# A gated linear-attention scan whose steps are joined across two head groups, with bookkeeping work moved between steps and engines

## The chip, the cores and the metric

One Trainium2 chip, all 8 cores. Each core computes one of the 8 batch items with the same program, and no core talks to another. The metric is the device time in microseconds (us) of the slowest core, as the median of the runs shown.

## What is computed

Per batch item, x is [4096, 1024] in float32:

```
xn   = layernorm(x)
q, k, v = xn @ W_q, xn @ W_k, xn @ W_v          # 16 heads of 64
aK   = sigmoid(xn @ Wg_K + bg_K); aC = sigmoid(xn @ Wg_C + bg_C)
for t in range(4096):                            # per head, states S_K, C, G of 64x64
    C0  = aC[:, None] * C
    G   = aK[:, None] * G + k[:, None] * (k @ C0)[None, :]
    S_K = aK[:, None] * aK[None, :] * S_K + k[:, None] * k[None, :]
    C   = C0 + q[:, None] * v[None, :]
    o   = q @ (S_K @ C - G)
y = x + o @ W_o + gelu(xn @ ternary(W1).T + b1) @ ternary(W2).T + b2
```

ternary(w) divides by the mean of |w|, rounds and clips to -1, 0, 1. FF is 4096.

## The kernel before, in words

**Two parts.** Part A (`tensor_a`, `scalar_a`, `vector_a`, `sync_a`, `gpsimd_a`) makes the scan, all projections and the ternary weights. Part B (the functions with `_b`) makes most of the feed-forward network with a Strassen-like scheme of seven products; the change doesn't touch its work, only the waits for its first banks.

**The scan.** The recurrence is computed in chunks of L = 128 tokens, CH = 32 of them, c = 0 to 31. The 16 heads of a chunk go in two groups g of 8 (n = 2c + g numbers the groups), as four pairs i times two halves q of the partitions. Each group has four steps:

- step A (L833): scores U (pU) and B (pB) from the scaled k and q; VectorE masks them into `U_sb` and `B_sb` (L1357).
- step B (L854): state S_K times Xs and then key products Kt times U into pT; VectorE multiplies by PR into `F_sb` (L1365).
- step C (L877): M from F into pU, W (state and values) into pB; VectorE masks M into `M_sb`, ScalarE turns W into `Wn_sb` (L1165).
- step D (L903): the output of the group in pT (state terms from `F_sb` and Xs, values times `M_sb`, `Wn_sb` times `U_sb`), which ScalarE copies to `attn`; and the three sums that renew the states, which VectorE adds and scales (`step_d`, L1354 on).

The eight steps of a chunk (s = 0 to 3 for g = 0, 4 to 7 for g = 1) are matmuls on 64-row or 64-column tiles of the array. Behind each step TensorE has a gap with dense units on the full array.

**The dense units.** `gap_units(c, CH)` (L39) writes out by hand which units stand in each of the 8 gaps: q, k (4 units for two chunks each), g (gates of chunk c + 1, two of K and two of C, each 512 columns), v, cum (cumulated gates, four of four small matmuls), col (one matmul that spreads the decay over the state's shape, from `R_sb`, which GpSimd makes at s = 4), wo (output projection of the chunk before) and f1 (first units of the feed-forward network, in the last two chunks). `Dense` numbers all units in order; unit i writes PSUM bank `pD[i % 3]` and so waits until unit i - 3 has been evicted (by ScalarE, or for col by VectorE's `decay`). ScalarE evicts in the same order, 512 columns each; a cum takes two exponentials, the second gate unit of a kind is followed by a softplus over 1024 columns.

**The bookkeeping.** `norm_steps` says at which step VectorE takes the layernorm statistics of chunk c + 4, ScalarE the root, and VectorE the normalization of chunk c + 3. `of_k`, `of_c` (VectorE) scale k and q by the gates for the next chunk, `decay` makes `SS`. `sum_slots` lists the steps at which ScalarE sums |w| of one of 64 tiles of W1 and W2 (L1145; chunks 1 to 12); VectorE's `thresholds` (L1381) follows at the end of chunk 12. `Tern` lays out the 64 tiles of chunks 13 to 28, one in two steps: VectorE scales and rounds (`to_int`, L1376), ScalarE takes the sign (`from_int`, L1149), SP issues the transposing DMA, VectorE combines fp8 tiles (`combine`, L1410), GpSimd's queue stores them. SP's queue issues, in program order, the loads, the transposes of Kt (`turn_kp`) and Zt (`turn_z`), and the loads of the finished W1 (`load_w1`, chunks 29 and 30).

**Each engine runs its list in order**, and waits on semaphores with what stands behind it.

## Time and profile before

| | |
|---|---|
| median of 3 runs | 1823.35 us (1822.33 to 1823.38) |
| the profiled execution | 1825.93 us; its slowest core's span 1824.3 us |
| spans of the 8 cores | 1815.0 to 1824.3 us |
| granted TensorE clock, mean of the cores | 0.995 to 0.998 of full speed |
| busy: PE, VectorE, ScalarE | 96%, 67%, 50% of the span |
| idle of ScalarE for tiles of W (sums) | 29.6 us, 17 times |

How to read it: times are from the first to the last instruction of the slowest core, core 4. An engine's "busy" is the time in which one of its instructions ran. PE is TensorE's matmul pipe, DVE VectorE, ACT ScalarE, POOL GpSimd, SP the queue that issues DMAs. Lnnn is a line of the kernel. `x8` behind a row says that 8 instructions alike are merged into it. A matmul's length holds its way through the array, so that neighbours overlap; a block's cost is the distance from its start to the start of the next. Some matmul records are missing from the trace.

### The profile page before, as it was taken

How to read it: one execution, taken by the hardware profiler on the slowest of the kernel's cores; microseconds unless marked ns; L12 is line 12 of the kernel's file. 1: busy time of each engine (PE TensorE's matmuls, PEld its weight loads, DVE VectorE, ACT ScalarE, POOL GpSimd, SP SyncE). 2: the span in 40 equal slices, each digit the busy share in tenths (PEclk: the TensorE clock that was granted, in tenths of full speed). 3: DMA queues.
4: the chain of work that ended last, by engine and by line, in shares of the span. 5: the costliest groups of instructions: out<-in, count | busy, mean ns of one | idle time of the engine just before them, and what ended most of it. 6: DMA issues, size and time to landing. Idle time of an engine off the chain costs nothing.

```text
span 1824.3 us, 45913 instructions; the slowest of 8 cores (1815.0 to 1824.3 us)
## 1 busy us (share of the span) xinstructions
PE 1754.0 (96%) x17221; PEld 1158.8 (64%) x17376; DVE 1223.9 (67%) x2008; ACT 921.2 (50%) x1768; POOL 92.1 (5%) x123
## 2 busy tenths in 40 slices
PE   3899999999999999999999999999999999999999
PEld 1566666666666666666666774848575766767584
DVE  2176756575788888888886547575757565666656
ACT  3446776767666676667675440615142332425160
POOL 1000000000011111111110000000000000000000
PEclk9999999999999999999999999999999999999999
DMA  9927646664586677775864632112131313030301
GB/s 177 173 88 199 164 128 167 181 160 131 146 187 162 183 171 185 160 186 168 175 161 133 224 122 82 59 43 97 41 99 35 105 36 105 30 110 24 115 2 64
DMA packets 208190, 227.11 MB, mean 124 GB/s; under 512 B 139204, under 2 KB 155748, under 8 KB 207080
## 3 DMA queue, kind: packets, MB, share of 16 engines
q1 hardware_dynamic: 196728, 196.37, 40.3%
q0 software_dynamic: 11248, 27.79, 6.8%
q8 instruction: 145, 2.38, 0.6%
q14 instruction: 69, 0.57, 0.1%
HBM read 157.01 MB, written 47.19 MB: 112 GB/s over the span
## 4 chain that ended last, share of the span: by engine, by line
PE 88%; DVE 4%; DMA 3%; issue 2%; ACT 1%; SPq 0%; DVEq 0%; ACTq 0%; POOLq 0%
PE pD L780 18%; PE pD L760 10%; PE pU L1046 8%; PE pU L1024 7%; PE pB L1046 6%; PE pB L1024 6%; PE pD L1046 5%; PE pD L1024 4%; PE pD L824 4%; PE pT L1046 3%; PE pT L1024 3%; DMA Kt<-IAKp 2%; PE pD L810 2%; PE pD L789 1%; DMA wgk_sb<-wgk 1%
## 5 line engine op out<-in xcount | busy, mean ns | idle before, releaser
L1113 ACT ACTIVATE e_scr<-pD 128x512 f32<-128x512 f32 x128 | 76.6, 599 | 125.4 <-PE pD L780 125.1
L1329 DVE TENSOR_TENSOR M_sb<-pU,consts_s 128x512 bf16<-128x512 f32 x128 | 82.4, 686 | 80.0 <-PE pU L882 79.9
L1230 ACT ACTIVATE cpx<-pU 128x512 f32<-128x512 f32 x38 | 22.7, 597 | 223.9 <-PE pU L1024 216.7
L780 PE MATMUL pD<-wgc_sb,xn_fm 128*128 128x512 bf16 x512 | 122.5, 382 | 5.9 <-ACT e_scr L1113 2.8
L780 PE MATMUL pD<-wgk_sb,xn_fm 128*128 128x512 bf16 x510 | 122.1, 382 | 2.3 <-issue 2.2
L760 PE MATMUL pD<-xn_fm,wq_sb 128*128 128x256 f16 x1024 | 119.9, 273 | 2.8 <-ACT Q_fm L1103 2.8
L780 PE MATMUL pD<-wv_sb,xn_fm 128*128 128x512 bf16 x467 | 116.8, 387 | 5.7 <-issue 4.2
L760 PE MATMUL pD<-xn_fm,wk_sb 128*128 128x256 f16 x1024 | 121.5, 275 | 0.0
L824 PE MATMUL pD<-wo_sb,attn 128*128 128x512 bf16 x478 | 113.4, 379 | 3.7 <-issue 2.9
L1046 PE MATMUL pB<-W2q,h_fm 128*128 128x512 fp8e4 x512 | 115.7, 379 | 0.0
L760 PEld LDWEIGHTS pD<-xn_fm,wk_sb 128*128 128x128 bf16 x1024 | 98.5, 99 | 17.8
L760 PEld LDWEIGHTS pD<-xn_fm,wq_sb 128*128 128x128 bf16 x1024 | 96.5, 98 | 16.2 <-issue 3.4
L1230 ACT ACTIVATE cpx<-pT 128x512 f32<-128x512 f32 x38 | 22.7, 597 | 154.7 <-PE pT L1046 125.4
L1360 DVE TENSOR_TENSOR sumst<-pU,SCG 128x256 f32<-128x256 f32 x64 | 27.2, 425 | 101.6 <-PE pB L940 101.6
L1329 DVE TENSOR_TENSOR U_sb<-pU,consts_s 128x512 bf16<-128x512 f32 x128 | 82.2, 683 | 11.3 <-PE pU L837 9.1
L1046 PEld LDWEIGHTS pB<-W2q,h_fm 128*128 128x128 f16 x512 | 50.1, 98 | 60.4
L780 PEld LDWEIGHTS pD<-wgk_sb,xn_fm 128*128 128x128 f16 x512 | 50.4, 98 | 57.7 <-issue 1.9
L1046 PE MATMUL pU<-W2q,hS 128*128 128x512 fp8e4 x384 | 86.8, 379 | 0.0
L1046 PE MATMUL pD<-W2q,hS 128*128 128x512 fp8e4 x384 | 86.8, 379 | 0.0
L780 PEld LDWEIGHTS pD<-wgc_sb,xn_fm 128*128 128x128 f16 x512 | 50.5, 99 | 56.3 <-issue 1.9
L1145 ACT ACTIVATE wstage<-wstage 128x1024 f32<-128x1024 f32 x64 | 68.5, 1070 | 29.7 <-DMA wstage<-w 29.6
L824 PEld LDWEIGHTS pD<-wo_sb,attn 128*128 128x128 bf16 x512 | 47.4, 98 | 54.6
(189 smaller groups left out, 3938.6 us busy)
## 6 DMA issues: line engine op xcount, KB each, us to landing
wstage<-w SPq DMA_DIRECT2D x96, 512.0 KB, 4.5
wstage<-w SPq DMA_DIRECT2D x64, 256.0 KB, 3.3
xB_sb<-x SPq DMA_DIRECT2D x32, 512.0 KB, 4.8
y<-xB_sb SPq DMA_DIRECT2D x32, 512.0 KB, 5.2
x_sb<-x SPq DMA_DIRECT2D x30, 512.0 KB, 5.0
ypart<-out_sb SPq DMA_DIRECT2D x32, 256.0 KB, 2.7
yp_sb<-ypart SPq DMA_DIRECT2D x32, 256.0 KB, 2.6
xnpart<-xn_fm SPq DMA_DIRECT2D x14, 512.0 KB, 5.7
```

What stands on the lines that cost most here:

```text
L760: mm = e.matmul(out[:, 256 * b:256 * (b + 1)], w[:, D * k + 128 * j:D * k + 128 * (j + 1)], xn_fm[cc % 2][:, 256 * k:256 * (k + 1)], start ...
L780: mm = e.matmul(out[:, :], xn_fm[(cc // 2) % 2][:, at:at + 128], W[n][:, D * k + 512 * h:D * k + 512 * (h + 1)], start=(kind == "v" and k ...
L789: mm = e.matmul(out[:, 128 * j:128 * (j + 1)], soft(g, cc)[:, 512 * h + 128 * j:512 * h + 128 * (j + 1)], maski, start=(j == 0), stop=(j = ...
L810: mm = e.matmul(out[:, 256 * b:256 * (b + 1)], lhs, rhs, start=(b == 0 and k == 0), stop=(b == 1 and k == 7), skip_group_check=True)
L824: mm = e.matmul(out[:, :], attn[cc % 2][:, 128 * k:128 * (k + 1)], W["wo"][:, D * k + 512 * h:D * k + 512 * (h + 1)], start=(k == 0), stop ...
L1024: mm = e.matmul(bank(g, q)[:, 256 * b:256 * (b + 1)], w1_piece(g[2] + b, q, k), moving[q][:, 256 * k:256 * (k + 1)], start=(q in (1, 6, 7) ...
L1046: mm = e.matmul(bank(g, q)[:, :], left(q, j, w), W2q[q][:, HB * w:HB * (w + 1)], start=(q in (1, 6, 7) and w == 0), stop=(w == 15), skip_g ...
L1113: e.activation(e_scr[:, 512 * h:512 * (h + 1)], src[:, :], AF.Exp, scale=-1.0).then_inc(s_ev, 1)
L1145: e.activation(wstage[i % 2][:, :], wstage[i % 2][:, :], AF.Abs, accum_out=accm[:, i:i + 1]).then_inc(s_abs, 1)
L1230: e.activation(cpx[n % 2][:, :], sets[n % 2][0][:, :], AF.Copy).then_inc(s_cpx, 1)
L1329: return e.tensor_tensor(four(dst, 128), four(src[:, :], 128), mask[:, None, :].to_broadcast([128, 4, 128]), ALU.mult)
L1360: e.tensor_tensor(sumst[:, 0:256], pU[0][:, 0:256], SCG[:, at:at + 256], ALU.add).then_inc(s_SC, 1)
```

## The change

The four steps of a group become two, 0 and 2. Step 0 of group n issues the scores of n and then `turn_over(n - 1)`: D's output terms of group n - 1 interleaved with B of group n, and the state sums of n - 1. Step 2 is C. Steps 1 and 3 have no scan work, only their gap. The output `o` goes into a bank of the dense rotation (a unit `("o", n)`) instead of pT; `U_sb` has two copies and `attn` three half-size ones; `R_sb` lies in `M_sb`. The state sums lie in pU[0] and pU[1], so that two additions of 256 and 512 columns do for three of 256. The units of the gaps, statistics, sums, combinations, `decay`, `turn_kp`, `turn_z` and `load_w1` stand at other steps. The rounding (`to_int`) goes from VectorE's tensor_scalar to ScalarE's Identity with scale and bias operands. V of chunk 0 is made ahead of the scan. In chunk 31 two f1 units and both wo units stand behind the last `turn_over`.

```diff
@@ gap_units @@
+    ck, cc = cum
     if c % 2 == 0:
-        gaps = [gk, gc + cum[0][0:1], [v[0], cum[0][1]], [v[1], cum[1][0]], wo + cum[1][1:2],
-                q[0:2] + col, q[2:3], q[3:4]]
+        gaps = [gk, wo[0:1], [gc[0], ck[0]], [gc[1], ck[1]], [v[0], cc[0]], [v[1], wo[1], cc[1]] + col,
+                q[0:2], q[2:4]]
     else:
-        gaps = [gk, k[0:2], [cum[0][0], gc[0]], [gc[1], k[2], cum[0][1]], [k[3], cum[1][0]],
-                [v[0], cum[1][1]], [v[1], wo[0]] + col, wo[1:2]]
+        gaps = [gk, k[0:1], [gc[0], ck[0]], [gc[1], ck[1], k[1]], k[2:4], [cc[0], cc[1]] + col,
+                [v[0], wo[0]], [v[1], wo[1]]]
 
     if c == 0:
-        w = [("v", 0, 0), ("v", 0, 1)]
-        gaps = [[w[0], cum[0][0]], [w[1], cum[0][1]], [v[0], cum[1][0]], [v[1], cum[1][1]],
-                q[0:1], q[1:2] + col, q[2:3], q[3:4]]
+        gaps = [[v[0], ck[0]], [ck[1]], [cc[0], v[1]], [cc[1]], [], col, q[0:2], q[2:4]]
     elif c == 1:
...
+        gaps = [[k[0], ck[0]], [k[1]], [k[2], ck[1]], [k[3]], [v[0], cc[0]], [cc[1]] + col,
+                [v[1], wo[0]], [wo[1]]]
     elif c == 2:
...
+        gaps = [[v[0], ck[0]], [wo[0]], [ck[1], v[1]], [cc[0]], [wo[1], cc[1]], col, q[0:2], q[2:4]]
...
     if c == CH - 2:
-        return [[u for u in g if there(u)] for g in gaps[:5]] + [ffn[0:2] + col, ffn[2:3], ffn[3:5]]
+        return [[u for u in g if there(u)] for g in gaps[:6]] + [ffn[0:2], ffn[2:4]]
     if c == CH - 1:
-        return [ffn[5:7], ffn[7:9], ffn[9:11], ffn[11:13], ffn[13:15], ffn[15:16], wo[0:1], wo[1:2]]
+        return [ffn[4:6], ffn[6:7], ffn[7:9], ffn[9:10], ffn[10:12], ffn[12:13], wo + ffn[13:14], []]
...
+def last_units(CH):
+
+    return fill_units()[14:16] + [("wo", CH - 1, 0), ("wo", CH - 1, 1)]
@@ first_units @@
-    return out + [("col", 0)]
+    return out + [("v", 0, 0), ("v", 0, 1), ("col", 0)]
@@ norm_steps, sum_slots, Tern @@
+    st, rs, no = {5: c + 4}, {7: c + 4}, {0: c + 3} if c else {}
...
-             for s in ((), (3, 5, 7), (1, 2, 3, 5, 6, 7))[min(c, 2)]]
-    where = [(c, s) for c, s in where if c % 6 < 5 or s not in (3, 5)]
+             for s in ((), (4, 5, 7), (0, 2, 4, 5, 6, 7))[min(c, 2)]]
...
-        at = ({0: (0,), 1: (1, 2), 4: (3,)}, {1: (0, 1), 2: (2,), 3: (3,)})[c % 2]
+        at = {1: (0,), 3: (1, 2), 7: (3,)}
@@ sync_a @@
-                        if c == CH - 3 and s in (2, 3, 4, 5):
+                        if c == CH - 3 and s in (4, 5, 6, 7):
...
-                        if c == CH - 2 and s in (3, 4, 5, 6):
+                        if c == CH - 2 and s in (4, 5, 6, 7):
...
                         if c % 2 == 0:
-                            if s == 3 and c + 1 < CH:
+                            if s == 4 and c + 1 < CH:
                                 turn_kp(c + 1)
-                            if s == 5 and c + 1 < CH:
+                            if s == 6 and c + 1 < CH:
                                 turn_z(c + 1)
@@ tensor_a @@
+                def turn_over(n):
+
+                    o = dense_bank(dense.at[("o", n)]) if n >= 0 else None
+                    if n >= 0:
+                        of_state(n, o)
+                    if n + 1 < NG:
+                        of_state_next(n + 1)
+                    if n >= 0:
+                        of_values(n, o)
+                    if n + 1 < NG:
+                        of_keys(n + 1)
+                    if n >= 0:
+                        state_terms(n)
...
-                        (step_a, step_b, step_c, step_d)[s % 4](c, s // 4)
+                        n = 2 * c + s // 4
+                        if s % 4 == 0:
+                            scores(n)
+                            if n > 0:
+                                turn_over(n - 1)
+                        elif s % 4 == 2:
+                            weights_of_values(n)
                         for u in gaps[s]:
                             piece(u)
+                        if s == 0 and n == 0:
+                            turn_over(-1)
@@ scalar_a @@
+                def to_int(i):
+                    w = wstage[i % 2][:, :]
+                    e.wait_ge(q_ld[i % 2], loaded(i))
+                    if i == 0:
+                        e.wait_ge(s_thr, 1)
+                    e.activation(w, w, AF.Identity, scale=colst[:, i // 32:i // 32 + 1],
+                                 bias=cbias[:, 3:4]).then_inc(s_int, 1)
...
+                        if s % 4 == 0 and n > 0:
+                            evict(("o", n - 1))
+                        elif s % 4 == 2:
                             step_c(n)
                         for u in gaps[s]:
                             evict(u)
                             if u[0] == "g" and u[3] == 1:
...
+                                softplus(u)
                         if (c, s) in sum_at:
                             sums(sum_at[(c, s)])
+                        if tern.rounded(c, s) is not None:
+                            to_int(tern.rounded(c, s))
                         if tern.signed(c, s) is not None:
                             from_int(tern.signed(c, s))
@@ vector_a @@
                     e.wait_ge(s_ST, n + 1)
-                    e.tensor_tensor(sumst[:, 0:256], pU[0][:, 0:256], SCG[:, at:at + 256],
+                    e.tensor_tensor(sumst[:, 512:768], pU[1][:, 0:256], SCG[:, at + 512:at + 768],
+                                    ALU.add).then_inc(s_Gst, 1)
+                    e.tensor_tensor(sumst[:, 0:512], pU[0][:, :], SCG[:, at:at + 512],
                                     ALU.add).then_inc(s_SC, 1)
...
+                        n = 2 * c + s // 4
+                        if s % 4 == 0:
+                            step_a(c, s // 4)
+                            step_b(c, s // 4)
+                            if n > 0:
+                                step_d((n - 1) // 2, (n - 1) % 2)
+                        elif s % 4 == 2:
+                            if s == 6 and nxt:
+                                decay(c + 1)
+                            step_c(c, s // 4)
+                        if s in no_at:
+                            norm(no_at[s])
                         if s in st_at:
                             stats(st_at[s])
...
+                        if nxt:
+                            if s == 4 + c % 2:
                                 of_k(c + 1)
...
+                            elif s == 6:
                                 of_c(c + 1)
```

The waits that go with it: the scores wait for the masked M and for `Wn_sb` of the group before; step 2 waits for F and for the two additions of state sums; the products of the keys in `of_keys` wait for the transposed Kt and for both halves of the masked U, as they did in step B.

## Rows read from the trace of the kernel before

**Rows 1.** The page, section 1: busy us (share of the span) and instructions.
```profile
PE 1754.0 (96%) x17221; PEld 1158.8 (64%) x17376; DVE 1223.9 (67%) x2008; ACT 921.2 (50%) x1768; POOL 92.1 (5%) x123
```

**Rows 2.** Chain that ended last, in order of time: start us, us, what.
```profile
62.37 1.73 PE pD L780 x8
...
229.56 3.60 PE pD L760 x32
...
412.46 3.60 PE pD L760 x32
...
971.39 3.60 PE pD L760 x32
```

**Rows 3.** Timeline of PE: start us, us, engine, line, operation, out<-in, shapes, count.
```profile
213.87 0.41 PE L862 MATMUL pT<-Xs,SCG 64*64 64x128 bf16 x8
214.21 0.41 PE L871 MATMUL pT<-U_sb,Kt 128*64 128x128 bf16 x8
...
221.72 0.39 PE L923 MATMUL pT<-U_sb,Wn_sb 128*64 128x128 bf16 x8
...
222.42 1.92 PE L760 MATMUL pD<-xn_fm,wq_sb 128*128 128x256 f16 x16
...
251.40 0.25 PE L908 MATMUL pT<-F_sb,SCG 64*64 64x128 bf16 x2
...
251.97 0.41 PE L916 MATMUL pT<-M_sb,V_tm 128*64 128x128 bf16 x8
252.22 0.39 PE L923 MATMUL pT<-U_sb,Wn_sb 128*64 128x128 bf16 x8
...
254.75 0.40 PE L837 MATMUL pU<-Xs,IAKp 64*128 64x128 bf16 x8
254.99 0.39 PE L848 MATMUL pB<-ERKn,IRZ 64*128 64x128 bf16 x8
```

**Rows 4.** Timeline of DVE, same columns.
```profile
255.26 1.29 DVE L1329 TENSOR_TENSOR U_sb<-pU,consts_s 128x512 bf16<-128x512 f32 x2
...
473.97 1.29 DVE L1329 TENSOR_TENSOR U_sb<-pU,consts_s 128x512 bf16<-128x512 f32 x2 [0.17 <-DVE colst L1405]
...
765.58 1.55 DVE L1299 TENSOR_TENSOR IAKp<-K_fm,IAKp 128x1024 bf16<-128x1024 bf16 x1
```

**Rows 5.** Timeline of PE where it waited; in brackets idle us and releaser.
```profile
31.63 0.61 PE L744 MATMUL pD<-consts_s,xn_tm 128*128 128x128 bf16 x8
32.74 0.38 PE L776 MATMUL pD<-bias,consts_s 128*128 128x512 bf16 x1 [0.50 <-ACT e_scr L1113]
...
91.51 0.64 PE L871 MATMUL pT<-U_sb,Kt 128*64 128x128 bf16 x8 [3.29 <-DMA Kt<-IAKp]
...
475.41 0.41 PE L871 MATMUL pT<-U_sb,Kt 128*64 128x128 bf16 x8 [2.32 <-DVE U_sb L1329]
...
1004.01 0.41 PE L871 MATMUL pT<-U_sb,Kt 128*64 128x128 bf16 x8 [2.48 <-DMA Kt<-IAKp]
1004.58 2.79 PE L780 MATMUL pD<-wgc_sb,xn_fm 128*128 128x512 bf16 x8 [0.16 <-issue]
```

**Rows 6.** Groups by line and shape: busy us, mean ns | idle before.
```profile
L1379 DVE TENSOR_SCALAR wstage<-wstage,colst 128x1024 f32<-128x1024 f32 x64 | 47.9, 749 | 0.8 <-DMA wstage<-w 0.8
...
L1145 ACT ACTIVATE wstage<-wstage 128x1024 f32<-128x1024 f32 x64 | 68.5, 1070 | 29.7 <-DMA wstage<-w 29.6
...
L1161 ACT ACTIVATE early<-wstage,cbias 128x512 fp8e4<-128x512 f32 x64 | 50.0, 837 | 0.0
...
L1154 ACT ACTIVATE early<-wstage,cbias 128x1024 fp8e4<-128x1024 f32 x32 | 44.2, 1382 | 0.0
...
L1132 ACT ACTIVATE spK<-e_scr,cbias 128x1024 bf16<-128x1024 f32 x29 | 33.3, 1148 | 2.7
```

**Rows 7.** Timeline of ACT, two queued evictions.
```profile
765.89 0.60 ACT L1120 ACTIVATE ERKn<-pD 128x512 bf16<-128x512 f32 x1
766.37 0.61 ACT L1122 ACTIVATE IRZ<-pD 128x512 bf16<-128x512 f32 x1
```

More of the change, by code:

```diff
@@ L105, in __init__ @@
         for c in range(CH):
-            for g in gap_units(c, CH):
+            for s, g in enumerate(gap_units(c, CH)):
+                if s % 4 == 0 and 2 * c + s // 4 > 0:
+                    self.order.append(("o", 2 * c + s // 4 - 1))
                 self.order += g
-        self.order += [("wo", CH - 1, 0), ("wo", CH - 1, 1)]
+        self.order += [("o", 2 * CH - 1)] + last_units(CH)
         self.at = {u: i for i, u in enumerate(self.order)}
@@ L315, in build @@
             Zt = [sbA("Zt%d" % i, [128, D], BF16) for i in range(2)]
-            U_sb = sbA("U_sb", [128, 2 * 512], BF16)
+            U_sb = [sbA("U_sb%d" % i, [128, 2 * 512], BF16) for i in range(2)]
             B_sb = sbA("B_sb", [128, 2 * 512], BF16)
@@ L326, in build @@
             ERst = [sbA("ERst%d" % i, [128, 8], F32) for i in range(2)]
-            attn = [sbA("attn%d" % i, [128, D], BF16) for i in range(2)]
+            attn = [sbA("attn%d" % i, [128, 512], BF16) for i in range(3)]
             out_sb = sbA("out_sb", [128, D], BF16)
@@ L685, in spread @@
                     if c > 0:
[L686 to L687 removed]
+                        e.wait_ge(s_dense, dense.at[("o", 2 * c - 2)] + 1)
+                    e.tensor_tensor(four(R_sb, 64), idst[:, None, :].to_broadcast([128, 8, 64]),
                                     last(EA).unsqueeze(2).to_broadcast([128, 8, 64]),
@@ L728, in tensor_a, with dense_bank @@
             def tensor_a(e):
-                def piece(u):
-                    kind, cc = u[0], u[1]
-                    i = dense.at[u]
-                    out = pD[i % 3]
+                def dense_bank(i):
                     if i >= 3:
@@ L738, in piece @@
                             e.wait_ge(s_ev, dense.ev[b])
+                    return pD[i % 3]
+                def piece(u):
+                    kind, cc = u[0], u[1]
+                    i = dense.at[u]
+                    out = dense_bank(i)
                     if kind == "tp":
@@ L815, in piece @@
                         e.wait_ge(s_R, cc + 1)
-                        e.matmul(out[:, :], bones, R_sb[:, :], start=True, stop=True,
+                        e.matmul(out[:, :], bones, R_sb, start=True, stop=True,
                                  skip_group_check=True).then_inc(s_dense, 1)
@@ L823, in piece @@
                         for k in range(8):
-                            mm = e.matmul(out[:, :], attn[cc % 2][:, 128 * k:128 * (k + 1)],
+                            a = attn[(2 * cc + k // 4) % 3]
+                            mm = e.matmul(out[:, :], a[:, 128 * (k % 4):128 * (k % 4 + 1)],
                                           W["wo"][:, D * k + 512 * h:D * k + 512 * (h + 1)],
@@ L852, in step_a, with of_state, of_state_next @@
                     mm.then_inc(s_B, 1)
-                def step_b(c, g):
-                    n = 2 * c + g
+                def of_state(n, o):
+                    c, g = divmod(n, 2)
+                    for i in range(4):
+                        for q in range(2):
+                            to = o[64 * q:64 * (q + 1), 128 * i:128 * (i + 1)]
+                            e.matmul(to, state(4 * g + i, q, 1), half(F_sb, q, i), start=(i == 0),
+                                     stop=False, tile_position=(64 * q, 64 * q), skip_group_check=True)
+                            e.matmul(to, state(4 * g + i, q, 2), half(Xs[c % 2], q, 4 * g + i), start=False,
+                                     stop=False, tile_position=(64 * q, 64 * q), skip_group_check=True)
+                def of_state_next(n):
+                    c, g = divmod(n, 2)
                     if n > 0:
-                        e.wait_ge(s_Oe, n)
+                        e.wait_ge(s_F, n)
                     if c > 0:
@@ L1191, in scalar_a @@
                         softplus(u)
-                late = None
                 for c in range(CH):
```

215 lines of the change are left out of this document (81 added, 134 removed).

## The prediction

> **What bounds the kernel now.** I read the page first: TensorE (PE) is busy 96% of the span, VectorE 67%, ScalarE 50% [rows 1]. So a change pays only where it takes time out of TensorE's own stream, or fills one of its few holes. The change lies in the scan (32 chunks of 128 tokens, two groups of heads each, some 91 to 1067 us); what follows is the same code. Then I read the chain that ended last, in order of time: the q and k units stand in it at fixed distances. Chunk 5's stands at 229.56 and chunk 11's at 412.46, three pairs of 60.97 us; chunk 29's at 971.39, nine pairs of 62.10 us after that [rows 2]. Such a row also gives the lengths of the dense units: q or k 1.76 (3.60 for two, less the change at the end), V or W_o 1.73 (as at 62.37), a gate 1.95 with its bias matmul. These nine hold the thresholds (end of chunk 12) and the rounding of W1 and W2 (chunks 13 to 28).
>
> Next, TensorE's timeline, block by block. The reader is to see starts, not lengths, for blocks overlap. Eight 64-row matmuls take 0.24 us to the next block if that has the same tile shape (254.75 to 254.99), but 0.34 us if the shape changes (213.87 to 214.21) [rows 3]. A change of tile shape costs 0.10 us. A gap of 0.16 us called "issue" ahead of seven matmuls is no idle time: the eighth record is missing.
>
> **Switches saved.** Before, a group's scan work is cut by four dense gaps. Step A has two changes of shape, B three, C two, D three: ten. Afterwards step 0 joins A, D of the group before and B: into 64x128, to 64x64, to 128x64, out; four. Step 2 is C: two. So four changes fall away, 0.4 us a group, 25.6 us over 64 groups. The matmuls stay the same in number and size: no other gain is in the blocks.
>
> **The new wait inside step 0.** Joined, the block from the scores' first matmul to the key products (which need the masked U) lasts, by starts, 0.24 + 0.34 (scores) + 0.46 (16 matmuls of D, 0.57 less a change) + 0.34 + 0.25 + 0.24 = 1.87 us [rows 3]. The mask starts 0.51 us after the scores (255.26 against 254.75) and takes 1.29; TensorE follows 0.15 later (473.97 + 1.29 = 475.26, then 475.41) [rows 4, 5]. That is 1.95 us: a wait of 0.1 us if VectorE is idle when the scores end. Before, two dense units hid it. Bounds: 0, and 1.2 us if one long VectorE operation stands ahead. I add up VectorE's queue by the mask's 0.6 us for 512 columns [rows 4], an estimate: four masks 2.4, F 0.6, state sums 2.0, statistics 1.55, terms of k 1.35 and of c 2.1, combinations 1.1 each. It is free 1 to 2 us ahead of each step 0, since the rounding left it (64 x 0.75 us [rows 6]). So 0.1. A whole step 0 is then 1.87 + 0.1 + 0.1 (in) + 0.70 (221.72 to 222.42) = 2.77 us. Net gain per group 0.3, per pair of chunks 1.2 us: a pair without other waits is 59.75 us.
>
> **The new waits for banks.** Dense units rotate over three PSUM banks, so each waits for ScalarE to have evicted the third unit back. The price of such a wait has a clean row: the unit that ends at 31.63 frees its bank for the one at 32.74, 1.11 us later, though only two short units lie between; TensorE stood for 0.50 us [rows 5]. Evictions last 0.60 us and start 0.48 apart when queued [rows 7].
> - Odd chunks, steps 4 and 5 are now k2, k3, cum, cum, col. col takes k3's bank; the two cums cover 0.43 us of 1.11: wait 0.68.
> - Behind k3's eviction ScalarE has the sum of weights (1.07 + a read, 1.04 in all) or the rounding, then two exponentials for each cum. V's first unit takes the first cum's bank: 0.3 + 0.48 + 1.04 + 0.48 + 0.75 = 3.05 us after k3's end, where TensorE wants it 0.43 + 0.68 + 0.30 + 0.79 = 2.2 after it: 0.9 in the stage of sums, 1.0 in the stage of rounding.
> - Even chunks of the rounding stage. From the second gate unit's eviction ScalarE is never idle: softplus (0.69 + 1.06), rounding, wo, the sign (1.28 to 1.46), Wn, gate, cum, rounding, gate, softplus, cum, sign, and only then o. That is 12.4 (W1) to 12.75 us (W2) to the bank's release, from 6.96 us after the chunk's start (2.77 + 3.9 + 0.3); V's second unit wants o's bank at 18.2 (two steps 0, one C of 0.79, four gates, W_o, V, three cums of 0.22). Wait 1.15 (W1), 1.5 (W2).
> - Odd chunks of the rounding stage, k1 behind the first cum: 0.35 to 0.55.
>
> The rounding on ScalarE has no row. Lower bound 1.07 us (128x1024 without operands per partition), upper 1.38 (W1's sign form; W2's takes two of 0.84); softplus, with one such operand, takes 1.15 [rows 6]. The rounding has two, so I take 1.25, at a pace of 1.1: one 0.1 step more. VectorE does it in 0.75. The Trainium skill says the same against this part (ScalarE: Activation LUTs, Rules for kernel authors: use VectorE for `add` and `mul`). By that page's cost formula an operation with two operands per partition would be an estimated 1.23 us.
>
> Pair in the stage of sums: 59.75 + 0.68 + 0.9 = 61.3 (before 60.97), of which the even chunk is 29.85 and the odd 31.45. Pair in the stage of rounding: 62.9 (W1), 63.45 (W2), mean 63.2 (before 62.10; a wait of q's eviction for IRZ that is in there goes).
>
> **The ledger.**
> - Chunks 0 to 4. Before, from 91.51 (key products, waiting 3.29 us for the transposed Kt [rows 5]) to 229.56 less the 5.3 us by which chunk 5 starts ahead of its k unit (0.6 scores, 3.9 gates, 0.8 step B): 132.75 us. Afterwards two more V units stand ahead of that wait. Chunk 0 behind it: 9.7 us for step 0's rest, cums, V and step 4 (part at the lower clock), 2 us waiting for F and the state sums (no dense unit is left in gap 4), then C, four q units and 0.85 for their eviction: 20.7. Chunks 1 and 2, 23.4 and 23.2 (col waits 0.7 in chunk 1, q 0.7 in chunk 2); chunk 3, 31.45; chunk 4, 29.85. Sum 128.6: -4.1.
> - Chunks 5 to 10: three pairs of 61.3 for 60.97: +1.0.
> - Chunks 11 to 28: before 558.93 us [rows 2], with 2.32 us of TensorE waiting for the mask behind the threshold work (475.41) [rows 5]. That work came late because the last sums did. The last sum now has slot 0 of chunk 12, and VectorE does the thresholds under q units: no wait. Afterwards 31.45 + 29.85 + 31.9 + 31.0 (chunks 11 to 14, the first of W1 still without a full ScalarE queue) + 7 x 63.2 = 566.6: +7.7.
> - Chunks 29 to 31 and the end: Kt of chunk 30 stood behind four loads of W1 and cost 2.48 us, and I take 1.6 of slow matmuls behind it (eight in 2.79 us [rows 5], usually 1.73 and the overlap; the next unit less); now two loads stand ahead, I leave 0.4. Two pairs' worth of switches -1.2; the last turn over stands alone, +1.6; chunk 29 even. Sum -3.3.
>
> Total -4.1 + 1.0 + 7.7 - 3.3 = **+1.3 us**. The profiled execution took 1825.93 us, 2.6 more than the median of 1823.35; I add the difference to the median: 1824.7. A measurement of this kernel can tell about 0.2% (3.65 us) from no change, so the forecast is no change.
>
> Moved at no cost: statistics to step 5 and norm to step 0 (VectorE has slack there, 0.7 us late at worst in odd chunks, and nothing waits within 4 us); o through pD instead of pT (the same eviction); the state sums in two additions instead of three. On SP's queue the transposes of Kt stand at steps 4 and 5, loads of weights behind them: a sum's tile may come late.
>
> **The rivals.**
> - *The banks don't bind* (0.25, all faster). If ScalarE runs 1 us ahead of my account, only 0.1 us a group and the 0.68 remain. For: ScalarE is 50% busy. Against: the 1.11 us row. Price: the 0.9, 1.0, 1.15 to 1.5 and 0.35 to 0.55 go, 4 us in sums and 20 in rounding: about 1800; half of it 1812.
> - *VectorE late at the scores* (0.17, slower). Place: the key products in step 0, which wait for both U masks with everything of TensorE behind. It decides once VectorE is still in an operation 0.5 us after the scores start; 0.6 us late in the 32 groups of rounding costs 19 us less what bank waits absorb, about 8: 1836. Against: my sum leaves it idle there. For: GpSimd makes R at that time now, and an operation of VectorE that normally takes 0.68 us took 1.55 beside R (765.58) [rows 4]. The Trainium skill narrows that (SBUF — State Buffer, Who interferes with whom): only VectorE operations with two SBUF inputs wait for GpSimd's reads. By that page masks and F, which read PSUM, would go on, and this rival would lose its cause; no row here has R beside a mask.
> - *Late tiles on ScalarE* (0.10). Sums at steps 4 to 7, their loads queued behind turn_kp: one wait of 1 to 1.5 us an even chunk of sums, +5: 1830.
> - *Nothing but order* (0.05): the joined blocks still pay their ten changes, and the waits cover them: 1823.
>
> **Numbers.** The ledger itself gets 0.43, with 1819 to 1831 as its own range (0.04 faster, 0.26 same, 0.13 slower). With the rivals: faster 0.04 + 0.25 + 0.02 = 0.31; same 0.26 + 0.05 + 0.04 = 0.35; slower 0.13 + 0.17 + 0.04 = 0.34. The range reaches down to half of the first rival and up to the second.
>
> **What would show it.** Step 0 as one run of 64-row and 128x64 matmuls, 2.6 to 2.8 us long, with about 0.1 us before the key products. TensorE waiting for ScalarE: for K_fm ahead of col, for ERKn or IRZ ahead of V, for o (attn) ahead of V's second unit in even chunks. Pairs of 61.3 and 62.9 to 63.5 us. The rounding at 1.25 us. No wait behind the threshold. I am wrong if the pairs of the rounding stage fall below 61 us, or if VectorE is the one waited for.

## The result, and the profile after

The changed kernel takes 1839.1 us in the median of 4 runs (1837.17 to 1839.98), the kernel before 1823.4 in 4 runs beside it (1822.33 to 1824.93): ratio 1.0083, 95% interval 1.0069 to 1.0096. The forecast was no change, 1824.7 us, with a range of 1810 to 1837 (its text reaches down to half of the first rival, 1812, and up to the second, 1836). It is slower by 15.7 us, above the range. Medians here and below are over all executions, some of which ran at a lower granted clock on a part of the cores and took longer; the ratios and their intervals leave those out.

In the profiled execution the 8 cores' spans are 1828.1 to 1838.5 us, 1832.6 in the mean; before, 1819.6. So 13.0 of the 15.7 us are in the mean of the cores. Core 4, which was the slowest before and carried the forecast's sum, is longer by 7.2 us alone (1831.5 against 1824.3).

The page of the kernel after, section 1 (against [rows 1]), core 2:

```profile
PE 1747.6 (95%) x17265; PEld 1164.5 (63%) x17376; DVE 1164.5 (63%) x1881; ACT 990.1 (54%) x1832; POOL 86.2 (5%) x123
```

What TensorE waited for, core 2: us in total, times, the longest.

```profile
PE pU L953 <- ACT K_fm L1137: 12.0, 14, 0.9
PE pD L781 <- ACT IRZ L1156: 9.7, 13, 0.8
...
PE pD L781 <- ACT attn L1129: 8.5, 10, 1.3
...
PE pT L905 <- DMA Kt<-IAKp: 6.3, 2, 3.7
PE pD L761 <- ACT Q_fm L1137: 5.7, 4, 4.4
```

The first three are waits for dense banks, of units that in the kernel before don't wait for them. `K_fm` ahead of L953 is the wait of col (L817) for the fourth k unit's bank; col's own record is often missing from the trace, and the wait then stands at step 2 behind it. `IRZ` is V's first unit behind the first cum, `attn` V's second unit behind o. The 0.9 ahead of L953 holds col's own unrecorded time: where the record is there the wait is 0.5 (e1 below). VectorE's masks (`U_sb`) are not in the list at all.

The chain that ended last, core 2, against [rows 2]: one k pair in each even-odd pair of chunks.

```profile
305.89 3.60 PE pD L761 x32
...
429.52 3.60 PE pD L761 x32
...
554.11 3.61 PE pD L761 x32
...
933.56 3.60 PE pD L761 x32
```

Two pairs of the stage of sums take 61.8 us each (123.63 / 2; 60.97 before), six of the stage of rounding 63.24 (379.45 / 6; before, 62.10 was the mean of nine with the threshold's chunks, and 61.82, 432.8 / 7, is that of the rounding alone). Step 0 and the even chunk's waits, PE's timeline against [rows 3, 5]:

```profile
581.15 0.40 PE L839 MATMUL pU<-Xs,IAKp 64*128 64x128 bf16 x8
581.39 0.39 PE L850 MATMUL pB<-ERKn,IRZ 64*128 64x128 bf16 x8
...
583.10 0.41 PE L905 MATMUL pT<-U_sb,Kt 128*64 128x128 bf16 x8
...
839.97 1.89 PE L781 MATMUL pD<-wv_sb,xn_fm 128*128 128x512 bf16 x8 [1.34 <-ACT attn L1129]
```

From the scores to the key products 1.95 us. ScalarE's timeline beside the first three rows shows what is ahead of o's eviction (`attn`); nothing in it waits. The last row above is of a later even chunk with the same list: there o's eviction starts at 839.24, takes 0.59, and TensorE goes on 0.14 us behind it.

```profile
581.06 1.27 ACT L1187 ACTIVATE wstage<-wstage,cbias,colst 128x1024 f32<-128x1024 f32 x1
582.19 0.63 ACT L1147 ACTIVATE e_scr<-pD 128x512 f32<-128x512 f32 x1
582.91 1.15 ACT L1166 ACTIVATE spC<-e_scr,cbias 128x1024 bf16<-128x1024 f32 x1
583.97 0.58 ACT L1154 ACTIVATE EA<-pD 128x512 bf16<-128x512 f32 x1
584.44 0.59 ACT L1156 ACTIVATE IAKp<-pD 128x512 bf16<-128x512 f32 x1
584.92 1.38 ACT L1196 ACTIVATE early<-wstage,cbias 128x1024 fp8e4<-128x1024 f32 x1
586.19 0.59 ACT L1129 ACTIVATE attn<-pD 128x512 bf16<-128x512 f32 x1
```

**Where the time went, by stages.** I read, on all 8 cores of each run, the start of the first scores of chunks 0, 2, 3, 4, 12, 14, 28 to 31 and of part B; the table has the means, in us. "Start" is all that is ahead of chunk 2.

| kernel | start | c 2 | c 3 | c 4-11 | c 12, 13 | c 14-27 | c 28, 29 | c 30 | c 31 |
|---|---|---|---|---|---|---|---|---|---|
| before | 137.6 | 24.4 | 30.5 | 244.0 | 63.5 | 432.8 | 61.1 | 34.1 | 34.0 |
| after | 134.3 | 28.1 | 31.8 | 246.5 | 61.7 | 442.8 | 62.0 | 31.1 | 36.7 |
| e1 rounding on VectorE | 134.9 | 28.2 | 31.7 | 246.8 | 60.5 | 425.2 | 60.7 | 30.6 | 36.6 |
| e2 k unit between | 134.6 | 28.4 | 30.4 | 242.3 | 60.4 | 433.4 | 61.3 | 31.0 | 36.7 |
| e3 both | 135.1 | 27.7 | 30.4 | 241.6 | 59.8 | 419.8 | 60.0 | 30.9 | 37.0 |
| e4 Kt at step 5 | 134.4 | 23.4 | 32.5 | 245.7 | 61.7 | 442.3 | 62.0 | 31.1 | 37.6 |
| e5 all three | 134.6 | 23.5 | 31.1 | 240.5 | 59.8 | 419.7 | 60.0 | 31.0 | 36.6 |
| e7 split step 0 | 135.4 | 30.0 | 30.8 | 247.2 | 61.8 | 429.8 | 61.4 | 30.9 | 37.3 |
| e8 sign behind o | 134.6 | 27.9 | 30.5 | 241.8 | 60.4 | 430.4 | 60.9 | 30.7 | 36.8 |
| before, rounding on ScalarE | 137.7 | 24.4 | 30.5 | 243.9 | 63.2 | 428.7 | 61.1 | 33.1 | 34.2 |

The 13.0 us of all cores are +10.0 in chunks 14 to 27, +2.5 in chunks 4 to 11, +3.7 in chunk 2, -3.3 at the start, -1.8 in chunks 12 and 13, and +1.9 in what is left (chunks 3 and 28 to 31). In the last of these one f1 unit, 1.8 us, went from chunk 30 to chunk 31, so that their -3.0 and +2.7 are to be read together.

### The profile page after: what moved, and what is told of

The parts are those of the page before. It is cut to its first block, busy times and chain, and to the rows that moved or that the text cites. A ratio compares the mean times of both kernels' runs of the same rounds, so it can differ in the third digit from the quotient of the medians.

```text
span 1838.5 us, 46085 instructions; the slowest of 8 cores (1828.1 to 1838.5 us)
## 1 busy us (share of the span) xinstructions
PE 1747.6 (95%) x17265; PEld 1164.5 (63%) x17376; DVE 1164.5 (63%) x1881; ACT 990.1 (54%) x1832; POOL 86.2 (5%) x123
## 4 chain that ended last, share of the span: by engine, by line
PE 89%; DMA 4%; ACT 3%; issue 3%; DVE 0%; SPq 0%; ACTq 0%; DVEq 0%; POOLq 0%
PE pD L781 17%; PE pD L761 11%; PE pU L1078 8%; PE pU L1056 7%; PE pB L1078 6%; PE pB L1056 6%; PE pD L826 5%; PE pD L1078 5%; PE pD L1056 4%; PE pT L1078 3%; PE pT L1056 3%; PE pD L811 2%; DMA Kt<-IAKp 1%; DMA wgk_sb<-wgk 1%; PE pT L905 1%
## 5 line engine op out<-in xcount | busy, mean ns | idle before, releaser
L781 PE MATMUL pD<-wgk_sb,xn_fm 128*128 128x512 bf16 x510 | 126.3, 392 | 4.5 <-issue 4.1
L826 PE MATMUL pD<-wo_sb,attn 128*128 128x512 bf16 x494 | 119.0, 379 | 1.2 <-issue 0.3
L781 PEld LDWEIGHTS pD<-wv_sb,xn_fm 128*128 128x128 f16 x512 | 46.9, 98 | 69.9 <-issue 20.4
L1078 PEld LDWEIGHTS pB<-W2q,h_fm 128*128 128x128 f16 x512 | 50.1, 98 | 60.4
L1179 ACT ACTIVATE wstage<-wstage 128x1024 f32<-128x1024 f32 x64 | 67.9, 1060 | 31.3 <-DMA wstage<-w 31.1
```

What stands on the lines that cost most here:

```text
L781: mm = e.matmul(out[:, :], xn_fm[(cc // 2) % 2][:, at:at + 128], W[n][:, D * k + 512 * h:D * k + 512 * (h + 1)], start=(kind == "v" and k ...
L826: mm = e.matmul(out[:, :], a[:, 128 * (k % 4):128 * (k % 4 + 1)], W["wo"][:, D * k + 512 * h:D * k + 512 * (h + 1)], start=(k == 0), stop= ...
L1078: mm = e.matmul(bank(g, q)[:, :], left(q, j, w), W2q[q][:, HB * w:HB * (w + 1)], start=(q in (1, 6, 7) and w == 0), stop=(w == 15), skip_g ...
L1179: e.activation(wstage[i % 2][:, :], wstage[i % 2][:, :], AF.Abs, accum_out=accm[:, i:i + 1]).then_inc(s_abs, 1)
```

## The experiments

Each stands beside runs of the kernel before on the same chip, with medians of 1822.9 to 1824.7 us; a ratio is to those.

**e1: the rounding back on VectorE.**

```diff
@@ scalar_a @@
-                        if tern.rounded(c, s) is not None:
-                            to_int(tern.rounded(c, s))
@@ vector_a, weights @@
+                    if tern.rounded(c, s) is not None:
+                        to_int(tern.rounded(c, s))
```

> The changed kernel with one thing undone: the rounding is on VectorE again, at the same steps. Theory (ScalarE's queue holds the banks): the waits for o ahead of V's second unit (1.15 to 1.5 us), for the first cum ahead of k's second unit (0.35 to 0.55) and the rounding's part of the wait ahead of V's first unit (1.0) go, and the 0.68 of col behind the fourth k unit stays; a pair of the rounding stage falls from 63.2 to 60.4 us and the kernel, over eight pairs, by 20 us or so to 1818. Rival (VectorE is what makes the new step 0 late, the banks only take the wait over): VectorE has 0.75 us more a step now, TensorE waits for the masks ahead of the key products, the pairs stay within 0.5 us of 63.2 and the time within 4 us of 1839.

Measured: 1818.0 us, ratio to before 0.9965 (0.9951 to 0.998). A rounding pair takes 60.75 us (425.2 / 7). TensorE's waits between 500 and 930 us on core 4, against the same window of the kernel after, below it:

```profile
PE pD L817 <- ACT K_fm L1137: 3.5, 7, 0.5
```

```profile
PE pD L781 <- ACT attn L1129: 7.0, 7, 1.3
PE pU L953 <- ACT K_fm L1137: 5.4, 6, 1.0
PE pD L781 <- ACT IRZ L1156: 4.5, 6, 0.8
...
PE pD L761 <- ACT IAKp L1156: 1.1, 4, 0.3
```

o, the exponentials and k1 are gone, col is left. VectorE took the work back without one wait for a mask: that rival is out.

**e2: the fourth k unit between the cums.** Odd chunks, steps 4 and 5:

```diff
-        ... k[2:4], [cc[0], cc[1]] + col,
+        ... [k[2], cc[0]], [k[3], cc[1]] + col,
```

> The changed kernel with two units of the odd chunks in another order: steps 4 and 5 are k, cum, k, cum, col where they were k, k, cum, cum, col. Theory (banks): col now takes the first cum's bank and V's first unit the fourth k unit's, both 2 us and more back, so the 0.68 and the 0.9 to 1.0 us go; a pair of the sums stage falls from 61.5 to about 60, one of the rounding stage from 63.2 to 61.6 (the fourth k unit now takes o's bank, which may cost some tenths where ScalarE is late), in all 16 to 20 us: about 1821. Rival (ScalarE's work is the limit in the odd chunk, not the order of the banks): the wait moves to the next unit, the fourth k unit behind o, the pairs lose less than 0.5 us and the time stays above 1834.

Measured: 1821.5 us, ratio 0.9989 (0.9978 to 0.9999), 17.6 us below the change by the medians. A rounding pair takes 61.92 us. The waits for `K_fm` ahead of col and for `IRZ` are gone; left on core 4 in the same window:

```profile
PE pD L781 <- ACT attn L1129: 7.8, 7, 1.3
PE pD L781 <- ACT K_fm L1137: 1.6, 7, 0.2
PE pD L761 <- ACT IAKp L1156: 1.1, 4, 0.3
```

**e3: both edits.**

> Both edits at once. Theory: no wait for a bank is left but some in chunks 0 to 3; a pair of either stage is 59.75 us plus some tenths (the matmuls' 60.95 of before less four shape changes of 0.1 us a group, plus the 0.1 us wait for the mask), so 7 pairs of rounding 3.4 us and 4 pairs of sums 1.6 us shorter, with the ends about 1807; faster than the kernel before by 0.9%. Rival (the joined blocks save nothing, the bank waits were in their place): pairs of 60.9 and more, as before, and about 1816 to 1823.

Measured: 1804.8 us, ratio 0.9895 (0.9877 to 0.9912). Between 500 and 990 us core 4 has one listed wait, of 0.5 us and without a releaser. A rounding pair takes 59.97 us, chunks 12 and 13 together 59.79 on all 8 cores within 0.01. The ledger's pair without other waits was 59.75.

**e4: Kt's transpose at step 5 of even chunks.**

```diff
@@ sync_a, even chunks @@
-                            if s == 4 and c + 1 < CH:
+                            if s == 5 and c + 1 < CH:
                                 turn_kp(c + 1)
```

> The changed kernel with one DMA moved on SP's queue: in even chunks the transpose of Kt for the next chunk is issued at step 5 where it was step 4, behind the load of the next weight tile and not ahead of it. Theory (the load stands behind a transpose that waits for VectorE's product, and ScalarE and then q's evictions stand behind the tile): the wait of 4.9 us for a tile in chunk 2 goes, chunk 2 takes 24 to 25 us on all cores where it takes 26 to 29, the time falls by 3 to 5 us to about 1835; the rounding stage is the same. Rival (chunk 2 is long because its own units wait, with ScalarE busy): chunk 2 stays over 27 us and the time within 2 us of 1839.

Measured: 1833.5 us, ratio 1.0051 (1.0035 to 1.0067). Chunk 2 takes 23.2 to 24.0 us, the rounding stage is as it was. What stood in chunk 2 of the kernel after, core 2, first SP's queue, then ScalarE, then TensorE:

```profile
SPq L478 <- DVE IAKp L1331: 6.9, 1, 6.9
```

```profile
158.50 1.06 ACT L1179 ACTIVATE wstage<-wstage 128x1024 f32<-128x1024 f32 x1 [5.83 <-DMA wstage<-w]
```

```profile
160.83 2.88 PE L761 MATMUL pD<-xn_fm,wq_sb 128*128 128x256 f16 x16 [4.39 <-ACT Q_fm L1137]
```

SP waited 6.9 us for VectorE's scaled keys with two loads of weight tiles behind, ScalarE 5.8 us for the tile with the evictions of q behind, TensorE 4.4 us for a bank. Chunk 3 is 0.7 us longer without it: a part of the wait was passed on.

**e5: the three edits.**

> Three edits at once: rounding on VectorE, the k unit between the cums, Kt's transpose at step 5 of even chunks. Theory (each edit takes away a wait of its own): the 4.5 us of chunk 2 come on top of 1804.8, so about 1800.5; chunk 2 at 23.2 us, pairs of rounding 60.0. Rival (chunk 2's stall only hides a later wait, as chunk 3 was 0.7 us longer where it was gone): within 2 us of 1804.8.

Measured: 1801.2 us, ratio 0.987 (0.9855 to 0.9885).

**e6 and e9: the loads of W1 at other steps.** On top of the three edits; e6 has all eight at step 7 of chunks 29 and 30, e9 the first four at steps 0 to 3 of chunk 30:

```diff
@@ e6 @@
-                        if c == CH - 3 and s in (4, 5, 6, 7):
+                        if c == CH - 3 and s == 7:
...
+                            for m in range(4):
+                                load_w1(e, 0, m)
@@ e9 @@
-                        if c == CH - 3 and s in (4, 5, 6, 7):
+                        if c == CH - 2 and s in (0, 1, 2, 3):
```

> The three edits, and the eight loads of the finished W1 all at step 7 of chunks 29 and 30, behind the transposes of Kt and Zt on SP's queue, where they stood between them from step 4 on. Theory (what is left of the wait for Kt of chunk 30, 0 to 2.6 us by core, is the loads issued ahead of the transpose): chunk 30 takes 29.9 us on all cores, where it took 29.9 to 34.6, and the slowest core, which is the one with the longest such wait, is 2 to 3 us sooner: about 1798. Rival (other DMAs of the chip delay the transpose, whatever stands ahead of it on the queue): chunk 30 still varies by over 2 us between cores and the time is that of the three edits within 1.5 us. A third way: the loads land too late for the first unit of the feed-forward network in chunk 30, which then waits, and the time is above 1802.

> The three edits (1801.2 us), and the four loads of the first half of W1 at steps 0 to 3 of chunk 30 where they were at steps 4 to 7 of chunk 29. Theory (four loads together stand ahead of the store of W_o's output, and spread ones ahead of the transposes; nothing of the scan is queued behind them in those steps): no wait for Kt of chunk 30 or for out_sb, chunk 30 at 29.9 to 30.5 us on all cores, and the time 1 to 3 us lower, about 1799. Rival (DMAs are what is scarce there, whoever issues them): the first unit of the feed-forward network or Kt of chunk 31 waits instead, chunks 30 and 31 together stay at 67.6 us and the time at 1801 or above.

Both missed. e6: 1807.1 us, ratio 0.9914 (0.9888 to 0.9939), chunk 30 at 32.5 to 36.4 us. No core waits for Kt there, and each has a new wait of 2.5 to 4.5 us, for a bank whose eviction needs the buffer that the store of W_o's output still holds; that the store is late for the four loads of 896 KB ahead of it fits, and wasn't tested apart. The slowest core's:

```profile
PE pD L777 <- ACT out_sb L1161: 4.2, 1, 4.2
```

e9: 1801.2 us, ratio 0.9882 (0.986 to 0.9905); chunk 30 falls to 30.6 us in the mean (31.0 with the three edits) and chunk 31 rises to 38.0 (36.6). The rival held by the time, with the two chunks at 68.6 us where it had 67.6, but not by the place: no core waits for Kt of chunk 31 or at the first f1 unit, and six have a gap of 0.6 to 2.5 us at a later f1 unit of chunk 31, for which the profile shows no releaser. That wait stays open.

**e7: two more shape changes in step 0.** The first unit of the gap stands between the key products and the state sums (base e3):

```diff
                     if n + 1 < NG:
                         of_keys(n + 1)
+                    for u in between:
+                        piece(u)
                     if n >= 0:
                         state_terms(n)
```

> The kernel with the first two edits (1804.8 us), and in each step 0 the first unit of the gap stands inside the joined block, between the key products and the state sums, which have the same tile shape: two more changes of shape in 62 groups and no other work. Theory (a change of tile shape costs 0.10 us, which is where the joined steps gain): 62 x 0.2 = 12.4 us more, pairs of rounding 60.8, about 1817. Rival (the 0.10 us read between blocks overlaps with something and isn't paid in the whole): under 4 us more, below 1809.

Measured: 1830.2 us, ratio 1.003 (1.002 to 1.004), about 25 more than e3, twice what was expected. Chunk 29, which has no tiles of W, shows the price alone: 30.36 against 29.91 us, 0.45 for four changes, so 0.11 us each. In the rounding stage a pair takes 61.39 for 59.97, 1.42 us more where the changes make 0.8. The rest is a wait that e3 doesn't have:

```profile
634.66 0.41 PE L905 MATMUL pT<-U_sb,Kt 128*64 128x128 bf16 x8 [0.67 <-DVE U_sb L1361]
```

The state sums come later, VectorE does everything behind them later, and is still busy as the next scores end. This is the rival "VectorE late at the scores", brought about by the edit and not foreseen. In the changed kernel VectorE is idle for 1.6 us or more ahead of each first mask between 500 and 930 us (all cores), with the rounding back on it, in e3, for 0.3 us at the least: there the rival is near.

**The rounding on ScalarE in the kernel before, and nothing else.** The same `to_int` as in the change, at the same steps.

> The kernel before with one part of the change alone: the rounding on ScalarE. Theory (the price is ScalarE's queue, 1.25 us more in every second step, and not the new order of the units): TensorE waits for evictions here too, 1 to 3 us a pair over eight pairs; about 1838, between 1831 and 1848. Rival (the order of the old gaps has the slack, and only with the joined steps is the queue too long): under 0.5 us a pair, the time within 4 us of the kernel before.

Measured: 1820.8 us, ratio 0.998 (0.997 to 0.9991). The theory is out; the rival has the place of the slack right, but foresaw no gain, and it is 4 us faster. A rounding pair takes 61.24 us for 61.82. The kernel before has waits here, first TensorE's and then ScalarE's (core 4, 500 to 930 us):

```profile
PE pD L760 <- ACT Q_fm L1103: 2.8, 7, 0.4
```

```profile
ACT Q_fm L1103 <- DVE IRZ L1309: 24.6, 7, 3.7
```

q's eviction waits for VectorE's product of the old q, and TensorE for the bank. With the rounding off VectorE both lines are gone, and with them two shorter waits of TensorE of 1.1 and 0.6 us: together 4.5 us in seven pairs, 0.64 a pair, which fits the 0.58. Busy time of each engine from 640 to 920 us (PE, PEld, DVE, ACT, POOL, clock, DMA share, GB/s), first this kernel on its slowest core, then the changed one:

```profile
640.00:920.00 280.00, 279.76 (x3424) 180.70 (x3422) 220.92 (x387) 229.29 (x373) 37.79 (x55) 1.00 0.71 175
```

```profile
640.00:920.00 280.00, 263.84 (x3295) 175.04 (x3323) 209.16 (x357) 224.47 (x363) 35.14 (x53) 1.00 0.67 172
```

ScalarE is busy 82% here, 80% in the changed kernel. With more on ScalarE, TensorE has no listed wait between 500 and 930 us (core 4). So it is not ScalarE's load by itself that costs; it is what is queued ahead of an eviction that somebody waits for.

**e8: the sign behind o.** Base e2. On ScalarE, the sign of steps 3 and 7 goes behind the eviction of o:

```diff
                         if s % 4 == 0 and n > 0:
                             evict(("o", n - 1))
+                            if held is not None:
+                                from_int(held)
+                            held = None
```

> The changed kernel with the k unit between the cums (1821.5 us, rounding on ScalarE), and on ScalarE the sign of steps 3 and 7 stands behind the eviction of o and not ahead of it: no work is taken away from ScalarE, only the order changes. Theory (V's second unit waits 1.3 us for o's bank in each even chunk because the sign, 1.3 to 1.5 us, stands ahead of that eviction): the wait goes, pairs of rounding fall from 61.9 to 60.6 or less, the time by 9 us or so to 1812. Rival (ScalarE has too much work in that stretch in any order): the wait moves to a later unit, and the time stays above 1818.

Measured: 1818.1 us, ratio 0.9963 (0.9949 to 0.9977), 3.5 less than e2 where 9 were expected; a rounding pair 61.48 us. The wait for `attn` is gone, and another stands two units on:

```profile
PE pD L817 <- ACT V_tm L1140: 3.1, 7, 0.5
```

Half theory, half rival: the order decides which unit waits, but the even chunk keeps a part of the wait in this order too.

**e11 and e14: the even chunk in the old order.** Base e2, rounding on ScalarE. e11 takes the whole list of before, e14 leaves q in gaps 6 and 7:

```diff
-        gaps = [gk, wo[0:1], [gc[0], ck[0]], [gc[1], ck[1]], [v[0], cc[0]], [v[1], wo[1], cc[1]] + col,
-                q[0:2], q[2:4]]
@@ e11 @@
+        gaps = [gk, gc + ck[0:1], [v[0], ck[1]], [v[1], cc[0]], wo + cc[1:2],
+                q[0:2] + col, q[2:3], q[3:4]]
@@ e14 @@
+        gaps = [gk, gc + ck[0:1], [v[0], ck[1]], [v[1], cc[0]], [wo[0], cc[1]], wo[1:2] + col,
+                q[0:2], q[2:4]]
```

> The changed kernel with the k unit between the cums (1821.5 us, rounding on ScalarE, 61.9 us a pair), and the units of the even chunks (from chunk 4 on) in the order of the kernel before: both gates of C in gap 1, V in gaps 2 and 3, both W_o units behind o in gap 4. ScalarE has the same work at the same steps, and o is still in the rotation. Theory (the order of the units around o is what makes the rounding dear): V is ahead of o now and o's bank is wanted by the second cum, 3.7 us behind o where V's second unit wanted it 2.4 us behind, so the 1.1 to 1.3 us go; pairs of rounding 60.4 to 60.9, about 1812. Rival (o in the rotation behind a full ScalarE queue costs the same in any order): the third unit behind o waits as long, pairs stay over 61.5 and the time over 1818.

> The run before this one moved the q units to gap 5 as well, where their eviction waits up to 3.9 us for VectorE's product of the old q (27 us in seven pairs), so it told nothing of o. Here q stays in gaps 6 and 7, and only the rest of the even chunk is in the old order: both gates of C in gap 1, V in gaps 2 and 3, one W_o unit in gap 4 and one in gap 5; rounding on ScalarE, the k unit between the cums (zero: 1821.5 us, 61.9 us a pair). Behind o the third unit comes as soon as before (2.65 us); ahead of o ScalarE's list is shorter, for the softplus of C and the exponentials of the first cums are done two gaps earlier. Theory (the gates and cums right ahead of o, with the rounding and the sign among them, made o's eviction late): no wait for attn in the even chunks, some tenths for the first cum ahead of V's second unit; pairs 60.9 to 61.3, about 1816. Rival (with o in the rotation ScalarE's rounding is too much in any order): pairs 61.8 or more, 1821 and above.

Both missed. e11: 1870.7 us, ratio 1.026 (1.0245 to 1.0275). q's units in gap 5 are too soon for `of_c`, which here stands at step 6 and must have used the old q; ScalarE's wait from 500 to 960 us, with every bank behind it:

```profile
ACT Q_fm L1137 <- DVE IRZ L1341: 27.2, 7, 3.9
```

e14: 1838.6 us, ratio 1.0076 (1.006 to 1.0093); a rounding pair 62.1 us, chunks 4 to 11 even 256.3. e14's waits from 500 to 960 us, core 1:

```profile
PE pD L790 <- ACT V_tm L1140: 4.2, 7, 0.7
PE pD L826 <- ACT attn L1129: 2.0, 7, 0.4
PE pD L781 <- ACT K_fm L1137: 1.6, 7, 0.2
PE pD L761 <- ACT IAKp L1156: 1.1, 4, 0.3
```

The wait for o is down to 0.4 us and a cum waits 0.7 instead: the old order is no cure in the rounding stage. But that stage holds only 1.4 of the 17 us that e14 is above e2; 14.0 are in chunks 4 to 11 (242.3 in e2), where nothing is rounded. There core 1 waits once in each even chunk:

```profile
PE pD L761 <- ACT Q_fm L1137: 11.6, 4, 3.6
```

Ahead of each of the four ScalarE has stood 5.1 to 6.2 us for a tile of the sums, and SP's queue for VectorE's scaled keys, up to 11.7 us: the chain of e4, whose edit e14 doesn't have, now in every even chunk. That is read from the trace; no run joins the two edits. e14's total so tells nothing of o.

That o in the rotation makes the difference to the kernel before would fit these runs, but none has joined steps and a bank of its own for o, since pT is used by the next group then. This stays open.

**V of chunk 0 back in its gaps**, on top of the three edits: one run first, then timed beside the three edits on the same chip (so e13 is e10's kernel, and e12 is e5's).

```diff
-        gaps = [[v[0], ck[0]], [ck[1]], ...
+        gaps = [[('v', 0, 0), v[0], ck[0]], [('v', 0, 1), ck[1]], ...
```

> The three edits, with V of chunk 0 in the gaps of chunk 0 again and not ahead of it. Theory (the two units fill the stretch until Kt is transposed): chunk 0 starts 3.5 us sooner, the wait for Kt is 1.7 us longer, for only one of the units still stands ahead of it, and the other fills a hole of 1 us; chunk 2 starts up to 1.7 us later. Rival: the start of chunk 2 is the same within 0.5 us in the mean of the cores, V's place was worth nothing.

> The three edits again, beside the next kernel, on the same chip: 1801 us, within 1.5 us of it, and faster than the kernel before by 1.3%. Both theories of the next kernel take this as their zero.

> The three edits with V of chunk 0 in its gaps again. Theory (V's place is worth nothing, since the wait for Kt takes over what the units covered: chunk 2 started at 134.4 us in the mean of the cores with it and at 134.6 without): the same as the three edits within 1.5 us. Rival (the one run of 1798.9 showed a gain): 2 us and more faster than the three edits.

Measured: 1798.9 us in the one run (chunk 2 starts at 134.4 us in the mean of the cores, 134.6 with the three edits); then 1801.0 us for the three edits, ratio 0.9874 (0.9858 to 0.9891), and 1802.0 with V back, 0.988 (0.9865 to 0.9895). V's place is worth nothing that can be told.

**The kernel before with only W1's loads moved** to the steps of the change.

> The kernel before with the loads of W1 at the steps that the change gives them (4 to 7 of chunks 29 and 30), and nothing else. The ledger took 2.1 to 3.7 us for this from core 4's own wait for Kt of chunk 30. Theory now (the wait differs from core to core and run to run, and the metric follows the mean of the cores as much as the one that was slowest): chunk 30 falls from 34.1 us in the mean to 32 or less, and the time by 1 to 3 us, to about 1822. Rival: no load ahead of the transpose matters, chunk 30 stays at 33 to 34 and the time within 1 us.

Measured: 1823.0 us, ratio 1.0002 (0.9976 to 1.0028). Chunk 30 falls from 34.1 us in the mean (32.3 to 36.5) to 32.2 on all cores, 1.9 us; in the time of the kernel it can't be told from nothing.

## Why the prediction was wrong

The sum was +1.3 us; in the mean of the cores it was +13.0.

- *Switches saved, 0.4 us a group*: right. e7's chunk 29 gives 0.11 a change where 0.10 stood, and e3's pair of 59.79 to 59.97 is the ledger's 59.75. Against the old steps without waits (61.24, the kernel before with the rounding on ScalarE) e3's rounding pair is 1.27 us less, forecast 1.2.
- *The wait inside step 0, 0.1 us*: right. Scores to key products 1.95 us, predicted 1.97. VectorE was nowhere late in the stages; GpSimd's R, which lies in `M_sb` now, runs beside a mask (core 2, kernel after):

```profile
616.41 1.28 DVE L1361 TENSOR_TENSOR B_sb<-pB,consts_s 128x512 bf16<-128x512 f32 x2
617.61 0.68 DVE L1377 TENSOR_TENSOR F_sb<-pT,PR 128x512 bf16<-128x512 f32 x1
```

```profile
616.84 1.05 POOL L685 TENSOR_TENSOR M_sb<-consts_s,EA 128x512 bf16<-128x512 bf16 x1 [7.05 <-PE pD L892]
```

  Masks take 1.28 us elsewhere too (1.29 in [rows 4]), F 0.68. By the Trainium skill (SBUF — State Buffer, Who interferes with whom) a VectorE instruction with at most one input in SBUF, outside of the two-port modes, doesn't contend with GpSimd. These two have one input in PSUM and one in SBUF, and here the trace agrees.
- *The waits for banks*: right in place and nearly in size. By the pairs, e1 has col's wait left and is 0.78 us above e3 (predicted 0.68), e2 has those for o and for the first cum left, with a short one, and is 1.95 above it (predicted 1.5 to 2.05), and the change is 3.29 above it (predicted 3.45), which leaves 0.56 for the wait ahead of V's first unit (predicted 1.0). That the sum came so near is in part luck, one wait larger and one smaller. The rounding stage: chunks 14 to 28 by the ledger 31.0 + 442.4 = 473.4 us, measured 474.2. The sums stage: pairs of 61.3, measured 61.6 (246.5 / 4), 1.2 us more over eight chunks.
- *The rounding on ScalarE, 1.25 us*: 1244 ns in the mean of 64. The cost formula of the Trainium skill (ScalarE: Activation LUTs, What ACT_TABLE_LOAD costs) gave an estimated 1.23, which agrees. The same page's rule to leave `add` and `mul` to VectorE (Rules for kernel authors) came out both ways here: 21.1 us in its favour in the changed kernel (e1), 4 us against it in the kernel before.
- *Chunks 0 to 4, -4.1*: this step failed. By the start of chunk 4 the mean is +1.7, where the ledger had -3.5 (its -4.1 less chunk 4's 0.6). Of these 5.2 us 4.9 are chunk 2: 28.1, predicted 23.2, and 23.4 with e4's edit. "A sum's tile may come late" stood in the text, and the rival had the chain right, the loads behind `turn_kp`, ScalarE behind the tile. I priced it as 1 to 1.5 us in each even chunk, +5 in all, and gave it 0.10; it was 4.7 us in the mean of the cores in one chunk (28.1 less 23.4), and beside the other waits and not in their place. That the totals agree is luck: e14 has it in all four even chunks from 4 to 11, and costs 14 us there. It should have been a term of the sum.
- *Stalls counted as gains on the slowest core*: this step failed too. The threshold's 2.32 us and some 4 us at Kt of chunk 30 were read on core 4 [rows 5]. They went, but chunks 12 and 13 took 65.03 us on core 4 and 63.5 in the mean, chunk 30 36.5 and 34.1. The changed kernel has its own such stalls, on another core: 34.3 us in chunk 30 on core 2. So of -3.3 for chunks 12 and 13 -1.8 came, and of -3.3 for the end -0.2 (chunks 29 to 31: +0.2, -3.0 and +2.7); and the slowest core stands 5.9 us above the mean, where it was 4.8.

Together 5.2 (start), 1.2 (sums), 1.5 (chunks 12 and 13), 0.8 (rounding) and 3.1 (end) are 11.8 us, the way from +1.3 to +13.0 but for rounding. The other 2.7 us, up to the medians' 15.7, are the slowest core's distance from the mean and the spread of the runs.

*The rivals.* The banks did bind (e1 to e3), VectorE was not late in the change (it is in e7), the joined blocks did save their changes (e3, e7), and the late tile came. With the 4.7 us of that tile in the sum the forecast would have been 1829.4.

## What to carry to other kernels

A bank rotation is priced by what stands in the evicting engine's queue ahead of each eviction, not by that engine's busy share: 82% busy cost nothing in the kernel before, 80% went with 3.3 us of waits a pair in the changed one, and moving one unit gave 17.6 us back. (These two differ in more than the order of the units: whether o's place in the rotation is a part of it stays open.) Give a gain on the slowest core's own stall only what the mean of the cores shows of it, since the next kernel has its stalls on another core. And where a text notes that a load may stand behind a waiting transpose, follow it to the end, with the wait of the queue, the tile and the bank, and put the result into the sum. The three edits (rounding on VectorE, one k unit between the cums, Kt's transpose one step later) keep the joined steps and give 1801.0 us, 1.3% faster than the kernel before.

## What the runs showed that I had not expected

- The rounding on ScalarE is a gain where nobody waits for the evictions behind it: 1820.8 us against 1824.7. What it gives back is a wait behind VectorE, of q's eviction for the product of the old q.
- Loads of W1, 896 KB each, put at three places changed what was late (Kt of chunk 30, the store of W_o's output, chunk 31), and no place made the kernel faster.
